# Attention and experts on one core: the third scores between two runs of projections and transposes, the values pass at the end of the step

**Trace summary.** One profiled execution on the slowest core, in us unless ns is written; L12 is line 12 of the kernel. 1 busy time (PEld: TensorE's weight loads), 2 busy tenths in 40 slices (PEclk: granted clock), 3 DMA queues, 4 the chain that ended last, 5 costly groups with the idle time before them and its releaser, 6 DMA issues.

```text
span 431.3 us, 8512 instructions
## 1 busy us (share of the span) xinstructions
PE 376.0 (87%) x2572; PEld 272.2 (63%) x2572; DVE 318.7 (74%) x1040; ACT 271.0 (63%) x787; POOL 292.8 (68%) x288
## 2 busy tenths in 40 slices
PE   1797779788998999979999999799999999799996
PEld 0495656565666666656666666666666666554675
DVE  5946787889777777767777775777777777376893
ACT  1715666655666666666666675667777767293882
POOL 2107868677888888868888887688777888621342
PEclk9956899999999999999999999999999999999999
DMA  8100000000200000001000000210000000300011
GB/s 243 33 2 0 1 2 1 2 0 2 75 0 2 0 2 3 1 12 63 0 1 0 0 1 1 74 49 0 1 0 1 0 2 1 100 0 2 0 49 49
DMA packets 11301, 8.31 MB, mean 19 GB/s; under 512 B 1506, under 2 KB 9860, under 8 KB 11268
## 3 DMA queue, kind: packets, MB, share of 16 engines
q1 hardware_dynamic: 11124, 7.88, 5.9%
q10 hardware_dynamic: 144, 0.07, 0.1%
HBM read 4.54 MB, written 1.05 MB: 13 GB/s over the span
## 4 chain that ended last, share of the span: by engine, by line
PE 64%; DVE 18%; issue 9%; ACT 6%; DMA 1%; DVEq 0%; SPq 0%; ACTq 0%
PE by L778 13%; PE s L761 13%; PE pt L769 11%; PE bx L740 7%; DVE PT L578 6%; PE bx L734 5%; DVE QL L550 5%; ACT PR L377 5%; PE pt L895 3%; PE pt L901 2%; PE pt L896 2%; DVE s L565 2%; PE s L721 1%; PE s L869 1%; DMA yT<-in_L_attn_x_dram 1%
## 5 line engine op out<-in xcount | busy, mean ns | idle before, releaser
L296 POOL TENSOR_SCALAR PR<-PR,rden 128x512 f32<-128x512 f32 (+3 forms) x256 | 272.8, 1087 | 80.1 <-DVE rden L572 80.1
L377 ACT ACTIVATE PR<-s,mn 128x512 f32<-128x512 f32 (+3 forms) x256 | 132.6, 526 | 99.3 <-DVE mn L565 99.0
L565 DVE CUSTOM_DVE_ANT_0 s<-s,pos_qk 128x512 f32<-128x512 f32 (+3 forms) x256 | 118.2, 523 | 13.6 <-PE s L761 8.4
L578 DVE COPY PT<-pt 128x256 f32<-128x256 f32 (+3 forms) x160 | 70.4, 473 | 58.3 <-PE pt L769 56.6
L769 PE MATMUL pt<-ident,PR 128*128 128x128 f32 x640 | 87.5, 276 | 17.3 <-DVE PT L578 17.3
L769 PEld LDWEIGHTS pt<-ident,PR 128*128 128x128 f32 x640 | 74.0, 142 | 32.9 <-issue 23.9
L778 PE MATMUL by<-PT,VS 128*64 128x256 f32 (+3 forms) x512 | 76.0, 439 | 0.9 <-issue 0.9
L761 PE MATMUL s<-KH,QH 64*128 64x512 f32 (+3 forms) x256 | 47.5, 363 | 13.7 <-ACT PR L377 11.8
L778 PEld LDWEIGHTS by<-PT,VS 128*64 128x64 f32 x512 | 34.1, 136 | 38.2 <-issue 31.2
L377 ACT ACTIVATION_READ_ACCUMULATOR PR<-s,mn 128x1 f32 x256 | 51.7, 202 | 0.0
L386 ACT ACTIVATE PT<-pt 128x512 f32<-128x512 f32 (+2 forms) x96 | 40.5, 456 | 16.7 <-PE pt L769 16.7
(11 more groups left out here) (180 smaller groups left out, 483.7 us busy)
## 6 DMA issues: line engine op xcount, KB each, us to landing
w_qk<-w_later SPq DMA_DIRECT2D x3, 512.0 KB, 3.2
yT<-in_L_attn_x_dram SPq DMA_DIRECT2D x4, 256.0 KB, 3.9
yT<-in_L_attn_w_kv_up_dram SPq DMA_DIRECT2D x4, 256.0 KB, 7.1
PR<-in_L_attn_x_dram SPq DMA_DIRECT2D x4, 256.0 KB, 4.2
w_v<-w_later SPq DMA_DIRECT2D x3, 256.0 KB, 3.1
out_dram<-VS SPq DMA_DIRECT2D x3, 256.0 KB, 2.3
yT<-in_L_attn_w_q_dram SPq DMA_DIRECT2D x1, 512.0 KB, 7.4
w_later<-in_L_attn_w_out_dram SPq DMA_DIRECT2D x1, 512.0 KB
```

What stands on the lines that cost most here:

```text
L296: last = nc.gpsimd.tensor_scalar(rows, rows, rden[i][:, col:col + 1], None, ALU.mult)
L377: last = nc.scalar.activation(PR[i][h][:, ROWS[j]:ROWS[j] + w], src[:, c0:c0 + w], ACT.Exp, scale=-1.0, bias=mn[i][:, col:col + 1], accum_ ...
L565: last = nc.vector.tensor_tensor_reduce(out=src[:, c0:c0 + w], in0=src[:, c0:c0 + w], in1=pos_qk[:, 512 - w:512], scale=1.0, scalar=3.0e38 ...
L578: last = nc.vector.tensor_copy(PT[h][:, 0:j + 1, j * P:(j + 1) * P], src[:, c0:c0 + (j + 1) * P].rearrange("p (t c) -> p t c", c=P))
```

**Starting point.**

| | before |
|---|---|
| median of 3 runs | 433.44 us (431.86 to 436.15) |
| profiled execution, time | 433.12 us |
| profiled execution, span in the trace | 431.3 us |
| TensorE matmuls busy | 376.0 us (87%) |
| VectorE busy | 318.7 us (74%) |
| ScalarE busy | 271.0 us (63%) |
| GpSimd busy | 292.8 us (68%) |
| chain that ended last | TensorE 64%, VectorE 18%, issue 9%, ScalarE 6% |

**Reference program.**

```python
xn = _layernorm(x, axis=-1)
latent_kv = xn @ w_kv_down
k, v = split(latent_kv @ w_kv_up)             # 16 heads of 64
q = xn @ w_q
att = softmax(where(causal, q @ k.T * scale, -inf))
y = att @ v
x = x + y @ w_out + experts(layernorm(xn))    # top-1 of 8 experts, gelu between two small products
```

**Patch.** On TensorE a step becomes: scores 0 and 1 of this unit; queries of the next; transposes 0 and 1 of the preceding unit; values of the next; scores 2; transposes 2, 3 and 4; keys of the next; and the values pass of the preceding unit, which before came one step later, between scores 1 and scores 2. Transposes 0 and 2 now always use pt0, 1 and 3 pt1, and 4 uses `by`. ScalarE and VectorE follow in the new order, and VectorE's single work of the first six steps moves into the middle of them. The load of the query and key weights is cut into two halves with a semaphore each.

```diff
+        tb_of = (pt[0], pt[1], pt[0], pt[1], by)
...
             def turned(u, k, m):
                 act.wait_ge(s_t, 5 * u + m + 1)
-                src = pt[(5 * k + m) % 2]
+                src = tb_of[m]
...
             def step(u, k, scores=True, turns=True, more=True):          # ScalarE
                 if scores:
-                    for n in range(2):
-                        for h in range(2):
-                            exps(u, k, n, h)
+                    exps(u, k, 0, 0)
+                    exps(u, k, 0, 1)
+                if more:
+                    high_queries_of(u + 1, 1 - k % 2)
+                if turns:
+                    turned(u - 1, kp, 1)
+                if scores:
+                    exps(u, k, 1, 0)
+                if more:
+                    values(u + 1, (k + 1) % ROUND)
+                if scores:
+                    exps(u, k, 1, 1)
+                if turns:
+                    turned(u - 1, kp, 3)
+                if scores:
                     exps(u, k, 2, 0)
                 if more:
-                    high_queries_of(u + 1, 1 - k % 2)
+                    high_keys(u + 1, 1 - k % 2)
                 if scores:
                     exps(u, k, 2, 1)
-                if turns:
-                    turned(u - 1, kp, 1)
-                if more:
-                    values(u + 1, (k + 1) % ROUND)
-                    high_keys(u + 1, 1 - k % 2)
-                if turns:
-                    turned(u - 1, kp, 3)
...
-            def step(u, k, r, scores=True, turns=True, old=True, more=True):
+            def step(u, k, r, scores=True, turns=True, old=True, more=True, also=None):    # VectorE
+                if old:
+                    keep(u - 2, 2 * (r if k >= 2 else r - 1) + ko % 2, ko // 2)
                 if scores:
                     minima(u, k, 0)
                     minima(u, k, 1)
                     inverse(u, i, 0)
-                if old:
-                    keep(u - 2, 2 * (r if k >= 2 else r - 1) + ko % 2, ko // 2)
+                if more:
+                    low_queries_of(u + 1, 1 - i)
+                if turns:
+                    turned(u - 1, kp, 0)
                 if scores:
                     minima(u, k, 2)
                     inverse(u, i, 1)
+                if also is not None:
+                    also()
                 if turns:
-                    turned(u - 1, kp, 0)
+                    turned(u - 1, kp, 2)
+                    turned(u - 1, kp, 4)
                 if more:
-                    low_queries_of(u + 1, 1 - i)
+                    low_keys(u + 1, 1 - i)
                 if scores:
                     inverse(u, i, 2)
-                if turns:
-                    turned(u - 1, kp, 2)
-                if more:
-                    low_keys(u + 1, 1 - i)
-                if turns:
-                    turned(u - 1, kp, 4)
...
             def step(u, k, r, scores=True, turns=True, old=True, more=True):     # TensorE
...
                     scores_of(u, k, 1)
-                if old:
-                    pe.wait_ge(a_v, u + 1 if scores else u)
-                    pe.wait_ge(v_c, 3 * (u - 1))
-                    pe.wait_ge(a_c, 2 * (u - 1))
-                    pv(ko)
-                if scores:
-                    pe.wait_ge(a_e, 6 * u + 2)
-                    scores_of(u, k, 2)
                 if more:
-                    if kn == 0:
-                        pe.wait_ge(d_wqk, 16 * rn)
+                    if kn < 2 and not (isinstance(rn, int) and rn == 0):
+                        pe.wait_ge(d_wqk[kn], 16 * rn)
                     project_q(kn)
...
                     project_v(kn)
-                    pe.wait_ge(v_q, u + 2)
-                    project_k(kn)
+                if scores:
+                    pe.wait_ge(a_e, 6 * u + 2)
+                    scores_of(u, k, 2)
                 if turns:
...
                     turn(u - 1, kp, 3)
                     pe.wait_ge(g_n, 3 * (u - 1) + 3)
-                    pe.wait_ge(v_c, 3 * (u - 1) + 2)
+                    if more:
+                        pe.wait_ge(a_v, u + 2)
+                    else:
+                        pe.wait_ge(v_n, u - 1)
                     turn(u - 1, kp, 4)
+                if more:
+                    pe.wait_ge(v_q, u + 2)
+                    project_k(kn)
+                if turns and scores:
+                    values_of(u - 1, kp)
+
+            def values_of(u, k):
+                pe.wait_ge(a_c, 2 * (u + 1))
+                pe.wait_ge(v_c, 3 * (u + 1))
+                pv(k)
```

More of the change, by code:

```diff
@@ L134, in attention_and_experts @@
         d_xa = [sem(f"d_xa{b}") for b in range(B)]
-        d_wqk = sem("d_wqk")
+        d_wqk = [sem(f"d_wqk{q}") for q in range(2)]
         d_wv = sem("d_wv")
@@ L231, in _ @@
             with sp.Fori(1, ROUNDS) as r:
-                sp.wait_ge(s_k, ROUND * r)
-                sp.dma_start(w_qk[:].bitcast(F32), w_later[:, bass.ds(2 * (r - 1), 2), 0:4, :].bitcast(F32)).then_inc(d_wqk, 16)
+                for q in range(2):
+                    sp.wait_ge(s_k, ROUND * r - 1 + q)
+                    sp.dma_start(w_qk[:, q:q + 1, :, :].bitcast(F32),
+                                 w_later[:, bass.ds(2 * (r - 1) + q, 1), 0:4, :].bitcast(F32)).then_inc(d_wqk[q], 16)
                 sp.wait_ge(s_v, ROUND * r)
                 sp.dma_start(w_v[:].bitcast(F32), w_later[:, bass.ds(2 * (r - 1), 2), 4:6, :].bitcast(F32)).then_inc(d_wv, 16)
-            sp.wait_ge(d_wqk, 16 * (ROUNDS - 1))
+            for q in range(2):
+                sp.wait_ge(d_wqk[q], 16 * (ROUNDS - 1))
             sp.wait_ge(d_wv, 16 * (ROUNDS - 1))
@@ L412, in _ @@
             for k in range(HEAD):
-                if k == 3:
+                if k == 2:
                     rsqrt(1)
@@ L624, in _, with spread_now, root_now, normal_now @@
             statistics(xn, range(4, 8))
-            for k in range(HEAD):
[L626 to L641, removed]
+            def spread_now():
+                ordered(statistics(xn, range(8, 16)))
+                aggregate(range(NT))
+                variance()
+            def root_now():
+                newton(1)
+                normal(xhat, xn, range(0, 3))
+            def normal_now(t0, t1):
+                normal(xhat, xn, range(t0, t1)).then_inc(v_xhat, 1)
+            def queries_now():
+                dve.wait_ge(a_fold, 6)
+                low_queries(w_later[:, :, 0, :], w_later[:, :, 1, :], 2, PAIRS)
+            ALSO = (queries_now, spread_now, root_now, lambda: normal_now(3, 7), lambda: normal_now(7, 11),
+                    lambda: normal_now(11, 16))
+            for k in range(HEAD):
+                step(k, k, 0, turns=k > 0, old=k > 1, also=ALSO[k])
             with dve.Fori(0, ROUNDS - 1) as r:
@@ L765, in turn @@
             def turn(u, k, m):
-                i, dst = k % 2, pt[(5 * k + m) % 2]
+                i, dst = k % 2, tb_of[m]
                 for h, j, c0 in TURNS[m]:
@@ L782, in step @@
             def step(u, k, r, scores=True, turns=True, old=True, more=True):
-                kn, kp, ko = (k + 1) % ROUND, (k - 1) % ROUND, (k - 2) % ROUND
+                kn, kp = (k + 1) % ROUND, (k - 1) % ROUND
                 rn = r if k < ROUND - 1 else r + 1
@@ L847, in _ @@
                 step(UNITS - ROUND + k, k, ROUNDS - 1, more=k < ROUND - 1)
-            step(UNITS, ROUND, ROUNDS - 1, scores=False, turns=False, more=False)
             tb = hbank + ebank
@@ L856, in _ @@
                 last.then_inc(p_xhatT, 1)
-            step(UNITS, ROUND, ROUNDS - 1, scores=False, old=False, more=False)
+            step(UNITS, ROUND, ROUNDS - 1, scores=False, more=False)
             pe.wait_ge(v_pick, 1)
@@ L874, in _ @@
                 hidden(n)
[L875 to L878, removed]
+            values_of(UNITS - 1, ROUND - 1)
             def output_block(n):
```

**Predicted.** TensorE, nearly saturated at 10.29 us a step, was to be bound by a loop through ScalarE's exponentials and VectorE's inverse and copies: about 10.85 us, 0.55 us more, 17 us over 31 steps; 450 us predicted, range 437 to 459 us.

**Outcome.** New time over old: 1.0302, so slower.

The changed kernel takes 446.43 us (median of 4 runs, 445.73 to 446.67) against 432.65 us for the kernel before beside it: a ratio of 1.0302, with a 95% interval of 1.0239 to 1.0366. It is slower by about 13.8 us.

The account below looks back on a forecast made before the run.

Parts of the forecast that it names:

- The loop inside one step: Steady step: values pass waits for VectorE's last copies, these for the second inverse, that for ScalarE's second exponentials; step about 10.85 us.
- The forecast wait of over half a microsecond: TensorE, in front of the values pass: its own work would have ended over half a microsecond before the pass can start.
- The size of a step's loss: Steady loop: the step grows from 10.29 to about 10.85 us, 0.55 us more, as the copies overlap a little.
- 0.55 us more, over 31 steps 17 us: Whole loop: the loss of 0.55 us a step is counted for 31 steps, 17 us in all.
- The way to the other side: ScalarE's copies hide, only VectorE's own order counts: step about 10.0 us, time 425 us; faster by over 1% had chance 0.14.

**Why the prediction was right, and where its sum was not.**

The main cause of the loss of 13.8 us is the new place of VectorE's single work in the first six steps, in an order in which the values pass of the same step waits for what VectorE does next: with that work alone put back at the end of VectorE's step, and all else of the change kept, the kernel took 432.88 us, the time of before (ratio 0.9994, 0.9944 to 1.0045). It is not the only lever, and the shares of the two do not add up to the loss: with the single work left in its new place and VectorE's second inverse moved behind its copies, the kernel took 431.33 us.

- **The loop inside one step** was forecast from the trace of the kernel before: the values pass at the end of the step waits for VectorE's last copies, these for the second inverse, that for the second set of exponentials, which have three copies between them now. This is what the trace after shows, link by link, and moving the inverse behind the copies cut it: the steady step fell from 10.59 to 10.10 us, units 6 to 31 from 267.79 to 257.30 us and the first six steps from 80.81 to 72.83 us. The forecast wait of over half a microsecond in front of the pass is there too: 0.64 us.
- **The size of a step's loss** was forecast as 0.55 us, from a step of 10.85 us. It is 0.31 us. The second set ended 6.68 us after the first scores where 6.8 were taken; from there to the pass it took 1.60 us (211.67 to 213.27), where 0.3 us for inverse and handover and twice 0.76 us for the copies made 1.82. Start to start, two copies that follow each other took less than their durations, and the handovers were shorter than estimated.
- **The step of the sum that failed** was "0.55 us more, over 31 steps 17 us". It spread one loss evenly over all steps. In the traces, which are 12.6 us apart, the 25 steps from unit 6 on lose 5.45 us and the first six steps 12.22 us; the two ends give 5.07 us back, 2.90 of them before unit 0, where executions differ anyway. The diff showed the reason: VectorE's work of those steps moved from the end of its step into the middle, onto the very path that the forecast described, and it was not counted. So the time of 446.43 us fell into the forecast range, 437 to 459 us, close to its 450 us, in part by luck: with the forecast loop alone, the single work being put back, the kernel loses nothing (432.88 us).
- **The clock was not in the forecast at all.** In unit 4 TensorE idles for 2.16 us before the values pass, while VectorE normalises four tiles and then copies. The pass then takes 4.01 us, against 2.37 us in a steady step, with a granted clock of 0.50 from 90 to 93 us, the lower of its levels (1.2 of 2.4 GHz); the five passes of the first steps took 19.5 us instead of 5 x 2.37 = 11.9 us. Nine matmuls of no use put into the gap of each of these five steps kept the clock at 1.00 and the pass at 2.37 us in unit 4, and took the whole kernel from 446.43 to 440.45 us. So about 6 us of the loss went through the clock. Of the 13.55 us that the place of the single work costs, this leaves 7 to 8 us, by subtraction: the longer waits, and what the added matmuls left of the low clock (in unit 1, 1.99 us of waiting remained and the clock still fell to 0.50); these were not measured apart. The Trainium skill, in "TensorE: Matmul & The Clock Gate", section "HAM oscillation — how this bites in real kernels", tells of a kernel whose matmuls restart at half clock after each wait for data. The 0.50 seen behind each of these five waits agrees, with VectorE in the place of the data; the waits here, 2.16 to 3.91 us, are in four of the five cases shorter than the 3 to 5 us that it tells of.
- **The way to the other side**, a step of about 10.0 us if only VectorE's own order counted, came close to what the new order does with the inverse out of the path: the step is 10.10 us, its chain made of TensorE and VectorE alone, and the kernel took 431.33 us (425.06 to 434.60). As the change stands it is not reached, because the inverse stands ahead of the copies in VectorE's order and waits 0.63 us for ScalarE.
- **What brought no loss:** with the single work back at its place, the steady loop is still 0.31 us a step slower than before and the kernel is not. Its trace, of the shortest of its ten runs, gets that back in unit 0 (9.27 us against 11.45), in units 1 to 5 (54.1 against 57.1) and behind unit 31 (68.43 against 70.59). The first and the last of these stand in all four traces of the new order. Why units 1 to 5 gain is not shown: the single work runs during the values pass there, but it is also cut into other portions, and in the trace of the kernel before the granted clock reads 0.50 from 47 to 49 us, where this trace has 1.00.

What stays open: two of the three first steps of the loop's passes are shorter after the change in the profiles (10.59 and 11.60 us, against 11.66 and 12.20; the third has 12.63 against 12.40), which was not tried alone; and why the time before unit 0, 26.9 to 32.3 us in these profiles, varies. The traces show what goes with it: the granted clock falls to 0.50 at about 25 us where unit 0 starts at 26.88 us, at 23 us where it starts at 28.93 us, and between 21 and 22.5 us in the three that start it at about 32 us, in which TensorE also waits 2.0 to 2.3 us, in place of 1.1, for VectorE just before.

**What to carry to other kernels.**

When an order of work is changed, look at each engine's whole queue for what now stands ahead of the instruction that the bottleneck waits for: one-off work of the first steps is easily left out of a steady-state sum, and here putting it back alone took the whole loss away. Put such work where its engine waits anyway, here during the pass whose result it keeps next. A wait of the matrix engine is priced together with the clock of what runs right behind it, and an in-order wait for a slow partner (here the inverse, waiting for ScalarE) belongs behind the work that is ready.

**What was not expected of the hardware.**

Each of the five waits of TensorE in front of the values pass in the first steps, 2.16 to 3.91 us long and with TensorE busy on both sides, was followed by the lower clock (0.50). In unit 4 a wait of 2.16 us was followed by some 3 us at it, so that it cost 1.64 us on top of itself (4.01 against 2.37 us). Waits of 0.64 us, two in every steady step, left the clock at 1.00 (210 to 270 us). But the length of a wait does not settle it alone: a wait of 2.29 us earlier in the same trace, in front of the first scores of unit 1, left the clock at 1.00 in every microsecond from 36 to 44 us:

```profile
36.26 0.50 PE L776 MATMUL s<-KH,QH 64*128 64x512 f32 x2 [2.29 <-DVE KL L564]
```

Matmuls whose results nobody reads, nine in 2.22 to 2.23 us in each of five steps, bought 5.98 us of the kernel's time back.
